# Causal attention that divides its probabilities and takes its values as weights, and expert ranks counted by halves

**Trace summary.** The page is one execution under the profiler, slowest core; times in us unless marked ns, Lnnn a source line. Parts: engine busy times, 40 slices in busy tenths (PEclk is TensorE's granted clock), DMA queues, the critical chain, the costliest instruction groups (busy, mean ns, idle before and its releaser), DMA issues. The chain is left out here.

```text
span 3086.9 us, 52379 instructions
## 1 busy us (share of the span) xinstructions
PE 2657.9 (86%) x18592; PEld 1919.4 (62%) x18592; DVE 2032.6 (66%) x3619; ACT 1590.1 (52%) x3582; POOL 1079.6 (35%) x881
## 2 busy tenths in 40 slices
PE   7987997998567776999799799799599899995999
PEld 4755775775223334888576577586477677773777
DVE  4655775774667775666776677476666577776665
ACT  4457665665433443555665566555355423322555
POOL 1224223222134533777221322253277300000676
PEclk8989998999788888999899899999699999997999
DMA  3000000000200000000000000000243000000442
GB/s 137 2 2 1 2 2 1 2 2 1 82 0 0 0 0 28 31 39 14 1 1 2 1 2 2 25 42 2 70 123 110 1 1 1 1 1 0 125 123 69
DMA packets 10424, 80.84 MB, mean 26 GB/s; under 512 B 1688, under 2 KB 1688, under 8 KB 2712
## 3 DMA queue, kind: packets, MB, share of 16 engines
q1 hardware_dynamic: 10176, 77.59, 7.9%
HBM read 76.21 MB, written 1.38 MB: 25 GB/s over the span
## 5 line engine op out<-in xcount | busy, mean ns | idle before, releaser
L478 POOL TENSOR_TENSOR e_hr<-e_hidden,e_hh 128x512 fp32r<-128x512 f32 x392 | 506.2, 1294 | 276.0 <-ACT e_hh L436 275.7
L1499 POOL TENSOR_TENSOR l_turnedby<-l_turnedby,l_straight 128x512 f32<-128x512 f32 x128 | 164.5, 1285 | 515.6 <-DVE l_turnedby L1550 515.6
L500 DVE TENSOR_TENSOR e_acted<-e_gate,spread 128x512 f32<-128x512 f32 x304 | 210.3, 692 | 185.7 <-ACT e_gate L452 175.6
L950 ACT ACTIVATE t_probs<-t_sc,t_negmax 65x256 f32<-65x256 f32 (+2 forms) x384 | 164.6, 436 | 315.9 <-DVE t_negmax L1049 314.9
L452 ACT ACTIVATE e_gate<-e_gate 128x512 f32<-128x512 f32 x304 | 176.9, 582 | 270.7 <-PE e_gate L387 270.6
L509 DVE TENSOR_TENSOR e_hidden<-e_acted,e_up 128x512 f32<-128x512 f32 x328 | 225.6, 688 | 74.5 <-PE e_up L387 38.1
L436 ACT ACTIVATE e_hh<-e_hidden 128x512 fp32r<-128x512 f32 x392 | 244.7, 624 | 9.5 <-DVE e_hidden L509 6.7
L2051 POOL TENSOR_TENSOR m_hc<-m_state,m_c 128x1024 f32<-128x1024 f32 x64 | 151.4, 2367 | 233.4 <-DVE m_state L2118 177.5
L470 POOL TENSOR_TENSOR e_wr<-w_h,e_wh 128x384 fp32r<-128x384 f32 x50 | 50.6, 1013 | 496.7 <-ACT e_wh L430 496.7
L385 PE MATMUL e_gate<-e_xh,e_wh 128*128 128x512 f32 x392 | 163.9, 418 | 70.0 <-DVE e_xr L487 47.1
L866 PE MATMUL t_op<-t_v,t_turned 128*128 128x64 f32 (+1 forms) x1280 | 151.6, 243 | 16.3 <-DVE t_turned L1062 16.2
(11 more groups left out here) (333 smaller groups left out, 7108.6 us busy)
## 6 DMA issues: line engine op xcount, KB each, us to landing
spread<-share_dram SPq DMA_DIRECT2D x24, 1024.0 KB, 4.6
spread<-share_dram SPq DMA_DIRECT2D x8, 896.0 KB, 5.5
w_e<-w_e_dram SPq DMA_DIRECT2D x1, 6144.0 KB, 17.7
spread<-share_dram SPq DMA_DIRECT2D x8, 768.0 KB, 5.5
spread<-share_dram SPq DMA_DIRECT2D x8, 640.0 KB, 6.0
w_h<-w_h_dram SPq DMA_DIRECT2D x1, 4800.0 KB, 14.2
spread<-share_dram SPq DMA_DIRECT2D x8, 512.0 KB, 5.6
w_f<-w_f_dram SPq DMA_DIRECT2D x1, 3213.0 KB, 16.5
```

The source lines that it names most:

```text
L478: pool.tensor_tensor(hid_rest[:, n % 3, :], hidden[:, n % 2, :], hid_high[:, n % 3, :].bitcast(F32), ALU.subtract).then_inc(s.hidden_rest, 1)
L500: dve.tensor_tensor(acted[:, n % 2, :], gate_ps[:, n % 2, :], cut(spread[:, i % 2, :], g), ALU.mult).then_inc(s.weighted, 1)
L950: last = act.activation(probs[0:rows, h % 3, at:at + w], sc[0:rows, h % 2, at:at + w], ACT.Exp, bias=neg_max[0:rows, h, n:n + 1], accum_ou ...
L1499: pool.tensor_tensor(turned_by[:, u % 3, :], turned_by[:, u % 3, :], straight[:, u % 2, :], ALU.add)\
```

**Starting point.**

| what | before |
|---|---|
| median of 3 runs | 3087.15 us (3086.2 to 3089.32) |
| the profiled execution's own time | 3088.74 us |
| span of its trace | 3086.9 us, mean granted clock 0.934 |
| TensorE busy | 2657.9 us (86%) |
| VectorE busy | 2032.6 us (66%) |
| ScalarE busy | 1590.1 us (52%) |
| GpSimd busy | 1079.6 us (35%) |

**Reference program.**

```python
def _L1_attn_b_ref(x, ...):              # 16 heads of 64
    q = jnp.einsum('bpm,imh->bpih', x, W_Q) + b_Q
    k = jnp.einsum('bpm,imh->bpih', x, W_K) + b_K
    v = jnp.einsum('bpm,imh->bpih', x, W_V) + b_V
    scores = jnp.einsum('bpih,bqih->bipq', q, k) / attn_scale
    causal = jnp.tril(jnp.ones((S, S), dtype=bool))
    scores = jnp.where(causal, scores, jnp.float32(IGNORE))
    attn = jax.nn.softmax(scores, axis=-1)
    z = jnp.einsum('bpih,biqp->bqih', v, attn)
    return jnp.einsum('bqih,ihm->bqm', z, W_O) + b_O

def _gate(x2d, gate_w, gate_bias):       # 16 experts in 4 groups; the gate of 8 takes top 2 of a softmax
    scores = jax.nn.sigmoid(x2d @ gate_w.T)
    sfc = scores + gate_bias[None, :]
    top2, _ = jax.lax.top_k(sfc.reshape(T, G, E // G), 2)
    group_scores = top2.sum(-1)
    _, gidx = jax.lax.top_k(group_scores, TG)
    ...
    tmp = jnp.where(smask, sfc, 0.0)
    _, topk_idx = jax.lax.top_k(tmp, K)
```

**Modification.** In the ranks, each pair of experts is compared once in each direction by halves (half against half, then quarters, and so on), with "greater or equal" for the later of two and "greater" for the earlier, in place of a full comparison, a full test for equality, a product with a table and a sum. In the causal attention, the score blocks of 128 by 128 are issued one by one and only the two diagonal blocks get the mask; the sums are inverted on VectorE, the probabilities are multiplied by them on GpSimd before they are turned; the values are the weights and the turned probabilities move, so that the result comes out transposed, both heads of a pair in the two halves of the partitions; ScalarE copies it to t_ot. The transposes of the result and the two VectorE steps around them are gone, and t_turned has 4 buffers in place of 3.

```diff
-            big = more[:, :, :, :].rearrange("p t a b -> p t (a b)")[:, :, 0:n * n]\
-                .rearrange("p t (a b) -> p t a b", a=n)
-            eq = same[:, :, :, :].rearrange("p t a b -> p t (a b)")[:, :, 0:n * n]\
-                .rearrange("p t (a b) -> p t a b", a=n)
-            shape = [P, T, n, n]
-            other = v.unsqueeze(2).to_broadcast(shape)
-            own = v.unsqueeze(3).to_broadcast(shape)
-            order.step(dve.tensor_tensor(big, other, own, ALU.is_gt))
-            order.step(dve.tensor_tensor(eq, other, own, ALU.is_equal))
-            order.step(dve.tensor_tensor(eq, eq, before[:, 0:n, 0:n].unsqueeze(1).to_broadcast(shape), ALU.mult))
-            order.step(dve.tensor_tensor(big, big, eq, ALU.add))
-            order.step(dve.tensor_reduce(out, big, AX, ALU.add))
+
+
+            slots = more[:, :, :, :].rearrange("p t a b -> p (t a b)")[:, 0:T * n * n]
+            at, half = 0, n // 2
+            while half:
+                shape = [P, T * n // (2 * half), half, half]
+                two = v.rearrange("p t (b two h) -> p (t b) two h", two=2, h=half)
+                to = slots.rearrange("p (b two h c) -> p b two h c", two=2, h=half, c=n)
+                early, late = two[:, :, 0, :], two[:, :, 1, :]
+                dve.tensor_tensor(to[:, :, 1, :, at:at + half], early.unsqueeze(2).to_broadcast(shape),
+                                  late.unsqueeze(3).to_broadcast(shape), ALU.is_ge)
+                last = dve.tensor_tensor(to[:, :, 0, :, at:at + half], late.unsqueeze(2).to_broadcast(shape),
+                                         early.unsqueeze(3).to_broadcast(shape), ALU.is_gt)
+                at, half = at + half, half // 2
+            order.step(last)
+            order.step(dve.tensor_reduce(out, slots.rearrange("p (t a c) -> p t a c", a=n, c=n)[:, :, :, 0:n - 1], AX,
+                                         ALU.add))
...
-                    act.wait_ge(s.steps, 3)
+                    act.wait_ge(s.steps, 2)
...
-                order.step(dve.tensor_copy(before[:, :, :], net.w("k", "before16").rearrange(
-                    "p (a b) -> p a b", a=16)[:, 0:E, 0:E]))
...
+    across = kind == "causal"
...
-        turned = net.sbuf("t_turned", [P, 3, 384], ctx=ctx)
+        deep = 4 if across else 3
+        turned = net.sbuf("t_turned", [P, deep, 384], ctx=ctx)
...
+                        def block(j, q, k, at, start, stop):
+                            return pe.matmul(sc[:, j, at:at + P], head_q(2 * u + j, q),
+                                             head_k(2 * u + j, slice(k * P, (k + 1) * P)), start=start, stop=stop)
+
+                        diagonal = mask[:, 0:columns].rearrange("p (b k) -> p b k", k=P)[:, 0:3:2, :]
                         for j in range(2):
-                            pe.matmul(sc[:, j, 0:columns], net.ident16[:, :], mask[:, 0:columns],
-                                      start=True, stop=False)
-                        for q, a, b, at in segs:
-                            for j in range(2):
-                                last = pe.matmul(sc[:, j, at:at + b - a], head_q(2 * u + j, q),
-                                                 head_k(2 * u + j, slice(a, b)),
-                                                 start=False, stop=(q == tiles - 1))
-                                if q == tiles - 1:
-                                    last.then_inc(s.scores_ready, 1)
+                            block(j, 1, 0, P, True, True)
+                        for j in range(2):
+                            pe.matmul(sc[:, j, 0:columns].rearrange("p (b k) -> p b k", k=P)[:, 0:3:2, :],
+                                      net.ident16[:, :], diagonal, start=True, stop=False)
+                        for j in range(2):
+                            block(j, 0, 0, 0, False, False)
+                        for j in range(2):
+                            block(j, 1, 1, 2 * P, False, True).then_inc(s.scores_ready, 1)
 
                     def turn(h):
-                        pe.wait_ge(s.probs_ready, h + 1)
+                        pe.wait_ge(s.shared if across else s.probs_ready, h + 1)
...
+                    def mix_pair(u):
+                        r, c = u // pairs, u % pairs
+                        pe.wait_ge(s.turned_read, 2 * u + 2)
+                        piece = 2 * (2 * c * dim // v_w) + 1
+                        pe.wait_ge(s.side_read, uses["v", r * pairs + piece])
+                        if u >= 2:
+                            pe.wait_ge(s.out_copied, u - 1)
+                        for n, (q, k, _, _) in enumerate(blocks):
+                            for j in range(2):
+                                last = pe.matmul(op[64 * j:64 * j + 64, u % 2, q * P:(q + 1) * P],
+                                                 v_sb[:, r % 2, k, (2 * c + j) * dim:(2 * c + j + 1) * dim],
+                                                 turned[:, (2 * u + j) % deep, n * P:(n + 1) * P],
+                                                 start=(k == 0), stop=(k == q))
                         last.then_inc(s.mixed, 1)
...
+                                if across and lot_at(h, 0) is not None:
+                                    mix_pair(lot_at(h, 0))
+                                if not across and 0 <= h - 3 < all_heads:
                                     mix(h - 3)
-                                if lot_at(h, 1) is not None:
+                                if not across and lot_at(h, 1) is not None:
                                     turn_out(lot_at(h, 1))
...
+                    def copy_pair(u):
+                        r, c = u // pairs, u % pairs
+                        act.wait_ge(s.mixed, u + 1)
+                        if c == 0 and r >= 2:
+                            act.wait_ge(s.side_ready, uses["out", r - 2])
+                        act.activation(o_t[:, r % 2, c, 0:LEN], op[:, u % 2, 0:LEN], ACT.Copy)\
+                           .then_inc(s.out_copied, 1)
...
+                            if across and 0 <= h <= last_step and lot_at(h, 0) is not None:
+                                copy_pair(lot_at(h, 0))
...
+                    for h in range(all_heads if across else 0):
+                        pool.wait_ge(s.inverted, h // 2 + 1)
+                        for n, (q, a, b, at) in enumerate(segs):
+                            last = pool.tensor_scalar(probs[:, h % 3, at:at + b - a], probs[:, h % 3, at:at + b - a],
+                                                      sums[:, h, n:n + 1], None, ALU.mult)
+                        last.then_inc(s.shared, 1)
...
-                        if h >= 3:
-                            dve.wait_ge(s.mixed, h - 2)
-                        last = dve.tensor_copy(turned[:, h % 3, 0:whole * rows], tp[:, h % 2, 0:whole * rows])
+                        if h >= deep:
+                            dve.wait_ge(s.mixed, (h - 4) // 2 + 1 if across else h - 2)
+                        last = dve.tensor_copy(turned[:, h % deep, 0:whole * rows], tp[:, h % 2, 0:whole * rows])
...
-                                if lot_at(h, 0) is not None:
+                                if not across and lot_at(h, 0) is not None:
                                     scale_out(lot_at(h, 0))
-                                if lot_at(h, 1) is not None:
+                                if not across and lot_at(h, 1) is not None:
                                     copy_out(lot_at(h, 1))
+                                if across and j == 1 and h < all_heads:
+                                    dve.wait_ge(s.probs_ready, h + 1)
+                                    dve.reciprocal(sums[:, h - 1:h + 1, :], sums[:, h - 1:h + 1, :])\
+                                       .then_inc(s.inverted, 1)
```

More of the change, by code:

```diff
@@ L48 @@
               heads8=16,
-              floor=1, extra=1, eps=1, one=1, back=1, before16=256),
+              floor=1, extra=1, eps=1, one=1, back=1),
     "q": dict(m_bucket=256, m_local=256, m_causal=384, m_window=256),
@@ L548, in gate @@
         more = net.sbuf("g_more", [P, T, E, E], BF16, ctx=ctx)
-        same = net.sbuf("g_same", [P, T, E, E], BF16, ctx=ctx)
-        before = net.sbuf("g_before", [P, E, E], BF16, ctx=ctx)
         row = net.sbuf("g_row", [P, T], ctx=ctx)
@@ L691, in attention @@
         "extra_ready", "raw_ready", "sq_ready", "raw_split", "sq_split", "cos_ready", "sum_ready",
-        "norm_ready", "vec_steps", "act_steps", "cleared"])
+        "norm_ready", "vec_steps", "act_steps", "cleared", "inverted", "shared"])
     clears = 2 if near else 0
@@ L866, in mix @@
                                 last = pe.matmul(op[0:rows, g % 2, q * P + j * dim:q * P + (j + 1) * dim],
-                                                 turned[:, h % 3, n * rows:(n + 1) * rows],
+                                                 turned[:, h % deep, n * rows:(n + 1) * rows],
                                                  values[:, hr * dim:(hr + 1) * dim],
```

(24 more changed lines are left out.)

**Estimate beforehand.** TensorE bounded the causal attention before; after the change a loop through the exponentials and ScalarE's copy would, at 4.7 us a pair. 3087 - 64 (attention) - 23 (gates) = 3000 us, range 2968 to 3038 us.

**Effect.** Change in run time: -1.5%.

The changed kernel takes 3042.28 us (median of 4 runs, 3040.95 to 3044.05) against 3088.14 us before; the ratio is 0.9851, 95% interval [0.9839, 0.9863]. That is 46 us less, where the prediction said 87 us less, and outside its range.

A forecast was written before the change was run, and what follows sets the result against it.

The forecast's parts named there:

- forecast at 23 us less: Gates: ranking 16 experts about 9 us less, twice; ranks of the groups and gate of 8 experts 5 us more together.
- 4.9 forecast: Rank of 16 experts: eight new comparisons write 3840 elements where one wrote 4096 in 4.42 us; about 4.9 us with starts.
- the sum 4.15 as forecast: Rank of 16 experts: the sum reads 15 of 16 slots and takes 4.15 us.
- forecast at 64 us less: Causal attention: 1.0 us less for each of 64 pairs of heads, 64 us.
- TensorE would no longer be the bound: Causal attention: transposes, a third of the mask's columns and t_turned stalls leave TensorE, so a loop takes over as bound.
- the 4.7 us for a pair: Causal attention: a pair's time after the change, a 4.3 us loop plus about 0.4 us for value pieces and output projection.
- 5.71, counted from 14 pairs in 80 us: Causal attention before the change: 14 reciprocals in 80 us give 5.71 us a pair, 366 us for 64 pairs.
- 0.4 us a pair: Causal attention: value pieces and output projection add about 0.4 us on average to each pair.
- a loop of 4.3: Causal attention: mask to end of a pair's exponentials 3.75 us, plus about 0.55 us for ScalarE's copy and hand-overs.
- GpSimd's multiplications fit in its time for a head and delay only the turning: Causal attention: GpSimd's two multiplications for each head should fit in its 2.3 us for a head, delaying only the turning.
- expected to cost no more than before: Products with the values: still 12 instructions a pair, 128 moving columns for 64; heads overlap in different halves of the columns.

**Why the prediction missed.**

- **The direction was right, and the gates in sum.** The gates were forecast at 23 us less. With the new ranks alone in the old kernel, it took 3065.8 us for 3088.3, 22.5 us less. The rank of 16 experts went from 18.0 to 9.6 us: the eight comparisons took 5.45 us (4.9 forecast), the sum 4.15 as forecast. The gates' own stretches became 20.7 us shorter (2.3, 9.3 and 9.1), so that the sum came out at 22.5 is in part luck: 1.8 us of it lie elsewhere.
- **The attention was forecast at 64 us less and gave 23.5.** This is the whole miss. The step that failed is that TensorE would no longer be the bound, with the 4.7 us for a pair that followed from it. The mean pair went from 5.66 to 5.21 us. (The forecast started from 5.71, counted from 14 pairs in 80 us; that is 3 us over 64 pairs.)
- **The main cause: TensorE's own instructions still fill half of the pairs, and their extra work was entered at half its size.** Four of the 8 pairs of a sequence carry a value piece (a part of the projection of the values), and one of these the output projection. A plain pair needs 4.02 us of TensorE and one with a value piece 4.88 us; the latter stayed at 4.88 whether GpSimd's multiplication was left out, the copy moved to VectorE, or both. The output projection stands in full view: with 7 of its 8 parts left out, its step fell by 3.0 us, from 8.00 to 4.98, and the kernel from 3042.3 to 3022.3. Value pieces and projection were given 0.4 us a pair on top of a loop of 4.3; after the change they and what hangs on them are 5.21 - 4.45 = 0.76 us. The kernel before had shown it: its plain pairs took 4.86 us against a mean of 5.66, so 0.80. Reading only the mean step hid this. 0.36 us times 64 is 23 of the missing 40 us.
- **How much is TensorE's.** With GpSimd's multiplication left out, as if it cost nothing, the kernel took 3027.3 us, still 27 above the forecast. With ScalarE's copy moved to VectorE as well it took 3020.2 us, 20 above, and TensorE's stream, with a single named wait of 0.25 us in 8 pairs, took 39.6 us for 8 pairs, 4.95 a pair and not 4.7. So of the 42 us missed, 20 remain with both suspected waits removed (16 of them are 64 times 0.25), and 22 came from the chain through GpSimd and the copy, below.
- **The loop was mis-named, and so 0.15 us short.** The forecast loop, from scores through maxima, two exponentials and ScalarE's copy between them, was sized rightly at 4.3: the plain step took 4.29 us once the multiplication was left out. But the step that GpSimd's multiplications fit in its time for a head and delay only the turning (the transposing of the probabilities) failed. The plain pairs are held at 4.45 us by another loop: reciprocal, GpSimd's first head (1.5 us), turning, the values of the pair before, ScalarE's copy behind them and ahead of the second head's exponentials, reciprocal. GpSimd is busy for only 45 of 80 us, so this is a matter of latency in a closed chain and not of throughput. Products that held TensorE for 0.27 us more made the plain pair 0.26 longer, though TensorE waits for 0.43 of it. Cutting the chain at either end helps a little (4.29, or 4.36 us with the copy on VectorE), and cutting both leaves TensorE's 4.02.
- **The end of the stage was left out of the sum.** GpSimd's 3.0 us between the last exponentials and the last products left TensorE waiting, and the granted clock then fell to 0.50: 12.5 us from the last exponential to the last sum for 9.3 before. Without the multiplication it took 7.3 us at a clock of 1.00. All in all the multiplication on GpSimd costs 15 us of 3042.
- **The products with the values did better than said.** They were expected to cost no more than before, since the two heads would overlap. They hold TensorE for 0.81 us a pair where they held it for 1.33, a gain that was not in the sum. Issued head by head, the 12 products took 1.08 us and the kernel 3057.9 us, 15.6 us more than with the heads in turn; without the alternation the attention would have gained 8 us and not 23.5. The Trainium skill, page "TensorEngine Tiling (Array Packing)", Key Properties, says that different tiles can load weights and multiply in parallel. The trace fits that, with 0.27 us for a pair, which is less than a halving; but the order also changes which products follow each other into the same columns, so the reason is not shown.
- **Busy time on TensorE, a mean, hid the kinds of steps.** It was 76.75 of 80 us before and 76.71 after, though plain steps after the change hold up to 0.43 us of waiting (4.45 against 4.02). The waits between groups in the timeline, step by step, showed it. The Trainium skill, page "Perfetto Trace Analysis", Identifying the Most-Contended Engine, says that the busy share of matmuls is not a good measure of how close a kernel is to its limit, because pipelined instructions look smaller in the trace. Here the share stayed at 96% while a pair became 8% shorter; no run here tests the reason that the page gives.

**What to carry to other kernels.**

Split a stage into its kinds of steps before pricing a change: the mean step hid that the value pieces and the projection, 0.8 us a pair, are TensorE work that no shorter loop takes away. When work moves to an idle engine, ask not whether it fits in its idle time but which chain it enters, and what happens where the pipeline drains: there its whole latency shows, and here the granted clock fell to 0.50 with it. Comparisons that are done one after another while TensorE waits for them pay back in full what is taken from them: 18.0 to 9.6 us for a rank, twice.

**What the runs showed of the hardware.**

- GpSimd's multiplication by a column of scalars took 605 ns for 128 x 128 and 925 ns for 128 x 256 f32: 2.5 ns for each further element and about 285 ns for the start. VectorE's copy of 384 columns took 552 ns.
- At the end of the attention TensorE waited 2.42 us for GpSimd. It was busy for 2.51 of the 5 us around that wait, at a mean granted clock of 0.87, and the granted clock of the following 5 us was 0.50, the 1.2 GHz level; 12 products then took 1.55 us that take 0.88 at full clock:

```profile
2761.42 1.55 PE L888 MATMUL t_op<-t_turned,t_v 128*64 128x128 f32 x12 [0.65 <-DVE t_turned L1103]
```

- VectorE started a comparison of 1024 elements 1.15 us after the one before, which lasted 1.23: without a wait between them, neighbouring instructions overlap by 0.08 us. From start to start the comparisons took 1.13 to 1.15 us for 1024 elements, 0.60 for 512, 0.33 for 256 and 0.31 for 128: the last level's two started almost as far apart as those of the level before, and they lasted 0.71 and 0.95 us. So the eight took 5.45 us where 4.42 us times 3840/4096 is 4.1, and the forecast, with something for the starts, had 4.9.
